# Graph attention and state-space block: key side in plain float32, key blocks of batch 0 by GpSimd, transposed own features, a new order and another form of the layer norm

## The edit

The keys (`xkv`, `wk`, `wout` and the key features `skv`) are no longer split: one float32 matmul stands for three rounded ones. The key blocks of batch 0 are written by one GpSimd multiplication with a mask; the other batches keep their transfers. The token's own features are copied to `sf` as float32 by ScalarE and added by four transposes in place of eight rounded matmuls with an identity. The layer norm is (v - mean) * rstd, without the product mean * rstd on GpSimd. The lists of calls of all engines are reordered, in the preparation and in the turns. The cut diff leaves out buffer and semaphore names, some added waits, parts of the new preparation lists, and the short turn.

```diff
 # SyncE
+            sp.wait_ge(vo_copied, 1)
+            copies_of_values(0)
             sp.wait_ge(kbd_cleared, 1)
             sp.wait_ge(kh_copied, D * KT)
-            key_blocks(0)
-            sp.wait_ge(vo_copied, 1)
-            copies_of_values(0)
+            key_blocks(1)
             sp.wait_ge(vo_stored, 16)
             value_rows(0, 1, vo_first)
...
             for b in range(1, B):
                 copies_of_values(b)
-            key_blocks(1)
             load_xT(2)
 # GpSimd
+            def key_blocks(u):
+                pool.wait_ge(s_const, 16)
+                pool.wait_ge(kh_copied, D * KT)
+                own = const[:, C_HEAD:C_HEAD + HB].unsqueeze(1).unsqueeze(3).broadcast_to([P, D * KT, HB, M])
+                pool.tensor_tensor(kbd[:, u].rearrange("p d k h m -> p (d k) h m"),
+                                   kh[:, :, u * M:(u + 1) * M].unsqueeze(2).broadcast_to([P, D * KT, HB, M]), own,
+                                   ALU.mult).then_inc(own_blocks, 1)
...
                 pool.tensor_tensor(rstd[:, k], veps[:, k], half[:], ALU.pow).then_inc(rstd_s[k], 1)
-                pool.wait_ge(rstd_s[k], u + 1)
-                pool.tensor_tensor(mrs[:, k], mv[:, k, :, 0], rstd[:, k], ALU.mult).then_inc(mrs_s[k], 1)
...
             label_weights(0)
+            key_blocks(0)
+            input_scales()
             label_weights(1)
...
+            low_part("w2")
             skip_term(0)
+            probabilities(1, 0)
+            value_blocks(1)
+            probabilities(1, 1)
             x_parts(2)
-            value_blocks(1)
-            probabilities(1, 0)
-            low_part("w2")
-            probabilities(1, 1)
 # ScalarE, a turn
+            def features_full(u):
+                waited(act, own_added, u)
+                act.wait_ge(feat_l, u + 1)
+                act.activation(sf[:], bank(feat_bank(u), KT, N), ACT.Copy).then_inc(feat_full, 1)
...
                 features_high(ua)
                 gelus(uc, 0)
-                queries(ua, 0)
+                features_full(ua)
                 gelus(uc, 1)
                 s5_input(ub)
+                queries(ua, 0)
                 queries(ua, 1)
+                additive(ua)
                 gelus(uc, 2)
-                additive(ua)
+                if un is not None:
+                    label_float(un)
                 keep_y2(uc)
                 gelus(uc, 3)
+                exponentials(ua, 0)
+                exponentials(ua, 1)
+                load_gelu_table(ub)
+                transposed(ua, 0)
+                mlp_output(uc)
+                transposed(ua, 1)
                 if un is not None:
                     tokens_high(un)
-                exponentials(ua, 0)
-                exponentials(ua, 1)
-                transposed(ua, 0)
-                transposed(ua, 1)
-                mlp_output(uc)
                 mlp_input(ub)
 # TensorE
                 for k in range(KT):
-                    last = three(out, skv_h[:, k, keys_of], skv_l[:, k, keys_of], wout_h[:, k], wout_l[:, k], k == 0,
-                                 k == KT - 1)
+                    last = pe.matmul(out, skv[:, k, keys_of], wout[:, k], start=k == 0, stop=k == KT - 1,
+                                     skip_group_check=True)
...
                 pe.wait_ge(shifted_s, NT * u + NT)
+                pe.wait_ge(feat_full, u + 1)
...
-                        pe.matmul(out, sf_h[:, k, rows_t], ident_r[:], start=t == 0 and k == 0, stop=False,
-                                  skip_group_check=True)
-                        last = pe.matmul(out, sf_l[:, k, rows_t], ident_r[:], start=False, stop=False,
+                        last = pe.matmul(ps[:, FEAT, t * F + k * P:t * F + (k + 1) * P], sf[:, k, rows_t], ident,
+                                         start=t == 0 and k == 0, stop=False, is_transpose=True,
                                          skip_group_check=True)
 # TensorE, a turn
                 features(ua)
+                mlp_up(uc, 0)
                 condition_part(ua)
-                mlp_up(uc, 0)
                 mlp_up(uc, 1)
                 queries(ua, 0)
+                ln_transposes(ub, 0)
                 queries(ua, 1)
-                ln_transposes(ub, 0)
+                additive(ua)
+                s5_in(ub)
                 mlp_up(uc, 2)
-                s5_in(ub)
-                additive(ua)
+                scores(ua, 0)
                 mlp_up(uc, 3)
-                scores(ua, 0)
                 scores(ua, 1)
                 s5_out(ub)
                 mlp_down(uc, 0, ua)
+                mlp_down(uc, 1, ua)
+                mlp_down(uc, 2, ua)
                 s5_transposes(ub)
-                mlp_down(uc, 1, ua)
+                prob_transposes(ua, 0)
                 own_features(ua)
-                mlp_down(uc, 2, ua)
-                prob_transposes(ua, 0)
                 mlp_down(uc, 3, ua)
                 prob_transposes(ua, 1)
                 attend(ua, 0)
+                ln_transposes(ub, 1)
                 attend(ua, 1)
-                ln_transposes(ub, 1)
                 mlp_transposes(uc)
 # VectorE, a turn
                 nonzero(ua)
                 statistics(ub, 0)
+                aggregate(ub, 0)
                 features_low(ua)
-                aggregate(ub, 0)
-                gelu_low(uc, 0)
                 normalize(ub, 0)
                 label_biases(ua)
+                gelu_low(uc, 0)
                 gelu_low(uc, 1)
                 scan(ub)
+                gelu_low(uc, 2)
                 shift(ua, 0)
+                shift(ua, 1)
+                gelu_low(uc, 3)
+                sums(ua, 0)
                 gated(ub)
-                gelu_low(uc, 2)
-                shift(ua, 1)
-                sums(ua, 0)
                 sums(ua, 1)
-                gelu_low(uc, 3)
...
+                mlp_low(ub)
                 result(uc)
-                mlp_low(ub)
+                if un is not None:
+                    label_counts(un)
```

More of the change, by code:

```diff
@@ L67 @@
 C_BIASROW = C_ROW + P
-C_LATE = C_BIASROW + 1
+C_HEAD = C_BIASROW + 1
+C_LATE = C_HEAD + HB
 C_TIME = C_LATE
@@ L114, in constants @@
     c[64, C_BIASROW] = c[96, C_BIASROW] = 1
+    for h in range(HB):
+        c[h * G:(h + 1) * G, C_HEAD + h] = 1
     return c
@@ L201, in build @@
         sf_h, sf_l = sb("sf_h", [P, KT, N], F32R), sb("sf_l", [P, KT, N], F32R)
+        sf = sb("sf", [P, KT, N])
         qT = sb("qT", [P, D, KT, N])
@@ L266, in build @@
         s_cond, s_const_late = sem("cond_loaded"), sem("const_late_loaded")
-        split = {"wself": (wself, wself_h, wself_l), "xkv": (xkv, xkv_h, xkv_l), "wk": (wk, wk_h, wk_l),
-                 "wq": (wq, wq_h, wq_l), "wout": (wout, wout_h, wout_l), "w1": (w1, w1_h, w1_l),
+        split = {"wself": (wself, wself_h, wself_l), "wq": (wq, wq_h, wq_l), "w1": (w1, w1_h, w1_l),
                  "w2": (w2, w2_h, w2_l)}
-        loaded, high, low = ({n: sem(n + end) for n in split} for end in ("_loaded", "_high", "_low"))
+        whole = {"xkv": xkv, "wk": wk, "wout": wout, **{n: parts[0] for n, parts in split.items()}}
+        high, low = ({n: sem(n + end) for n in split} for end in ("_high", "_low"))
+        loaded = {n: sem(n + "_loaded") for n in whole}
         cleared, consts_r, cond_ready, qw_ready, kv_sums, nzkv_ready = (sem(n) for n in (
             "cleared", "consts_rounded", "cond_part_ready", "qw_ready", "kv_sums", "nzkv_ready"))
-        skv_ready, skv_hs, skv_ls, kh_ready, kh_copied = (sem(n) for n in (
-            "skv_ready", "skv_h_ready", "skv_l_ready", "kh_ready", "kh_copied"))
+        skv_ready, skv_copied, kh_ready, kh_copied = (sem(n) for n in (
+            "skv_ready", "skv_copied", "kh_ready", "kh_copied"))
         vo_ready, vo_copied, vo_stored, vo_first, vo_rest = (sem(n) for n in (
             "vo_ready", "vo_copied", "vo_stored", "vo_rows_first", "vo_rows_rest"))
-        own_added = sem("own_added")
+        own_added, own_blocks = sem("own_added"), sem("own_blocks_ready")
         kbd_cleared, bk4_ready = sem("kbd_cleared"), sem("bk4_ready")
@@ L287, in build @@
         x_high, x_low = sem("x_high"), sem("x_low")
-        row_sums, nz_ready, feat_ready, feat_h, feat_l = (sem(n) for n in (
-            "row_sums", "nz_ready", "feat_ready", "feat_h_ready", "feat_l_ready"))
+        row_sums, nz_ready, feat_ready, feat_h, feat_l, feat_full = (sem(n) for n in (
+            "row_sums", "nz_ready", "feat_ready", "feat_h_ready", "feat_l_ready", "feat_full_ready"))
         q_ready, q_copied = sem("q_ready"), sem("q_copied")
@@ L299, in build @@
         cur_a_s, cur_f_s, cur_g_s = sem("cur_a_ready"), sem("cur_f_ready"), sem("cur_g_ready")
-        stats_s, mv_s, veps_s, rstd_s, mrs_s, ln_s, lnt_ready = ([sem(f"{n}_{k}") for k in range(2)] for n in (
-            "stats_ready", "mean_var_ready", "var_eps_ready", "rstd_ready", "mean_rstd_ready", "ln_ready",
```

(162 more changed lines are left out.)

52 lines of the change are left out of this document (15 added, 37 removed).

## The program it belongs to

```python
def gat_attention(self_feat, cond_adj, label_bias, Wq, bq, Wk, bk, Wout, bout):
    kv = self_feat[:, :20]
    qh = (self_feat @ Wq.T + bq).reshape(B, N, H, dh)
    kh = (kv @ Wk.T + bk).reshape(B, 20, H, dh)
    aff = einsum('bnhd,bmhd->bnhm', qh, kh) * (1.0 / sqrt(dh))
    aff = where(cond_adj[:, :, None, :] > 0, aff, NEG) + label_bias[:, :, None, :]
    w = softmax(aff)
    out_t = einsum('bnhm,bmf->bnhf', w, kv)
    return (einsum('bnhf,hgf->bnhg', out_t, Wout) + bout...).reshape(B, N, F)
# self_feat = [v, q or 0] @ W_self.T + b_self;  x = v + relu(self_feat + attention_0 + attention_1)
y_mod = ln(x) * (1 + scale_a) + shift_a
y = x + gate_a * s5(y_mod)            # complex diagonal scan over the tokens
y_mod = (ln(y) * (1 + scale_c) + shift_c) * (1 + scale_ff) + shift_ff
out = y + gate_ff * (gelu(y_mod @ W1 + b1) @ W2 + b2)
```

## Where the time went without the edit

| what | value |
|---|---|
| median of 3 runs | 302.15 us |
| profiled execution: its own time, its span | 301.81 us, 300.0 us |
| busy: TensorE, VectorE, ScalarE, GpSimd | 257.1, 204.6, 164.8, 115.2 us |
| chain that ended last: TensorE, VectorE, SyncE's queue, ScalarE, DMA, GpSimd | 54, 16, 12, 6, 5, 3% |
| SyncE's issues of key blocks in that chain (line 368) | 5.5% of the span |
| key blocks: transfers, size, median from issue to landing | 64, 5.0 KB, 2.3 us |
| TensorE busy from 0 to 86.20 us, from 144.60 to 173.70 us (one turn) | 59.05 of 86.20, 28.07 of 29.10 us |
| granted clock, 70 to 80 us; in that turn | 0.66; 1.00 |

### Profiler output for the unedited kernel

The page is one execution under the profiler, slowest core; times in us unless marked ns, Lnnn a source line. Parts: engine busy times, 40 slices in busy tenths (PEclk is TensorE's granted clock), DMA queues, the critical chain, the costliest instruction groups (busy, mean ns, idle before and its releaser), DMA issues.

```text
span 300.0 us, 5172 instructions
## 1 busy us (share of the span) xinstructions
PE 257.1 (86%) x1902; PEld 241.3 (80%) x1902; DVE 204.6 (68%) x432; ACT 164.8 (55%) x303; POOL 115.2 (38%) x190
## 2 busy tenths in 40 slices
PE   0797898294599999999999999999999999886795
PEld 0595798283399898989898989898989898886694
DVE  1646369657666895699669867976797589649330
ACT  1635045253247818872886388538953893573381
POOL 5782034433945154506440753076207711430100
PEclk9999999877769999999999999999999999999999
DMA  6991396394003002400320032014000200010011
GB/s 213 399 384 40 76 298 224 117 275 135 2 0 102 2 0 58 115 0 2 94 79 1 21 101 55 0 37 129 6 2 0 73 1 2 1 37 0 0 37 35
DMA packets 22043, 23.68 MB, mean 79 GB/s; under 512 B 12721, under 2 KB 17330, under 8 KB 21634
## 3 DMA queue, kind: packets, MB, share of 16 engines
q1 hardware_dynamic: 21056, 22.38, 24.4%
q10 hardware_dynamic: 962, 0.98, 1.0%
HBM read 18.30 MB, written 4.72 MB: 77 GB/s over the span
## 4 chain that ended last, share of the span: by engine, by line
PE 54%; DVE 16%; SPq 12%; ACT 6%; DMA 5%; issue 3%; POOL 3%; ACTq 0%; POOLq 0%
PE ps L844 12%; PE ps L845 11%; PE ps L846 11%; SPq L368 5%; PE ps L961 5%; PE ps L932 3%; SPq L381 3%; SPq L375 3%; PE ps L974 2%; PE ps L983 2%; ACT mt L693 2%; DMA xT<-in_xT 2%; DVE bu L1306 2%; DVE bu L1316 2%; DMA vo_rows<-vo 2%
## 5 line engine op out<-in xcount | busy, mean ns | idle before, releaser
L492 POOL TENSOR_TENSOR soft<-soft,srec 128x640 f32<-128x640 f32 x16 | 23.0, 1457 | 67.6 <-DVE srec L1271 67.5
L844 PE MATMUL ps<-gl_h,w_h 128*128 128x256 f32 x128 | 38.3, 300 | 2.9 <-DVE soft L1263 2.3
L844 PE MATMUL ps<-m_h,w_h 128*128 128x256 f32 x128 | 37.6, 294 | 2.3 <-DVE m_l L1338 2.3
L846 PE MATMUL ps<-gl_h,w_l 128*128 128x256 f32 x128 | 36.1, 282 | 0.0
L845 PE MATMUL ps<-gl_l,w_h 128*128 128x256 f32 x128 | 36.1, 282 | 0.0
L846 PE MATMUL ps<-m_h,w_l 128*128 128x256 f32 x128 | 36.1, 282 | 0.0
L845 PE MATMUL ps<-m_l,w_h 128*128 128x256 f32 x128 | 36.0, 281 | 0.0
L1343 DVE TENSOR_TENSOR gl_l<-late,gl_h 128x512 fp32r<-128x512 f32 x32 | 23.3, 731 | 13.8 <-ACT gl_h L709 13.8
L674 ACT ACTIVATE pT<-ps 128x640 f32<-128x640 f32 x16 | 11.3, 705 | 37.7 <-PE ps L932 37.7
L706 ACT ACTIVATE late<-ps,small 128x256 f32<-128x256 f32 x64 | 26.9, 476 | 3.4 <-PE ps L846 2.9
L844 PEld LDWEIGHTS ps<-gl_h,w_h 128*128 128x128 f32 x128 | 24.3, 190 | 5.3 <-DVE soft L1263 4.3
(11 more groups left out here) (228 smaller groups left out, 748.4 us busy)
## 6 DMA issues: line engine op xcount, KB each, us to landing
adj<-in_adj SPq DMA_DIRECT2D x8, 440.0 KB, 3.5
vo<-ln SPq DMA_DIRECT2D x8, 320.0 KB
xT<-in_xT SPq DMA_DIRECT2D x8, 256.0 KB, 2.8
late<-in_wmod SPq DMA_DIRECT2D x1, 2048.0 KB, 11.2
x<-in_x SPq DMA_DIRECT2D x8, 256.0 KB, 3.9
stage<-in_w SPq DMA_DIRECT2D x2, 1024.0 KB, 6.7
out<-res SPq DMA_DIRECT2D x8, 256.0 KB, 3.8
vo_rows<-vo SPq DMA_DIRECT2D x4, 392.0 KB, 4.8
```

What stands on the lines that cost most here:

```text
L492: pool.tensor_tensor(soft[:, t], soft[:, t], srec[:, t].unsqueeze(2).broadcast_to([P, D * H, M]), ALU.mult).then_inc(probs_ready, 1)
L844: pe.matmul(out, wh, xh, start=first, stop=False, skip_group_check=True)
L846: return pe.matmul(out, wl, xh, start=False, stop=last, skip_group_check=True)
```

## On the chip

Run time went down by 6.5%.

The changed kernel takes 282.06 us (median of 4 runs, 281.16 to 282.52) against 301.41 us for the kernel before beside it: ratio 0.9353, 95% interval 0.9302 to 0.9403. The profiled execution has a span of 280.2 us, 19.8 us less than the 300.0 us of before.

| stretch | before, us | after, us | difference | predicted |
|---|---|---|---|---|
| preparation, to the first turn | 85.90 | 75.86 | -10.04 | -12 |
| six full turns | 260.60 - 85.90 = 174.70 | 241.26 - 75.86 = 165.40 | -9.30 | -3.6 |
| the short turns | 300.0 - 260.60 = 39.40 | 280.2 - 241.26 = 38.94 | -0.46 | -0.4 |

The account below looks back on a forecast made before the run. Queue chains were taken to bound the 86 us preparation, TensorE's work and waits the six turns. 302.15 - 12 - 3.6 - 0.4 = 286.15, say 286 us; 277 to 296 us in 8 of 10 cases.

Parts of the forecast that it names:

- the split of w2: Preparation: GpSimd's 4.51 us low part of w2, ahead of a probability TensorE needs, moved out of the way; 3 us less.
- Preparation: Before the first turn, 86 us bound by chains through the queues: about 12 us less.
- the eight transfers of key blocks: Preparation, SyncE's queue: batch 0's eight key-block transfers give way to one GpSimd product; 6 us less.
- the earlier values: Preparation: key side without splits, one matmul for three, so values are ready earlier and SyncE's queue moves up; 3 us.
- Turns: Six full turns of about 29.1 us, bound by TensorE's work and waits: 0.6 us net less each, 3.6 us over six.
- the own features: Each turn on TensorE: four transposes (0.36 us) replace eight matmuls (0.84 us); 0.48 us less.
- the wait for the mask: Each turn: TensorE's wait for the nonzero mask, up to 0.6 us, should go with the new order.
- new waits for the queries: Each turn: queries have one block of matmuls fewer to hide the features' split; offsets savings, no separate size.
- one more copy on ScalarE: Each turn: ScalarE gets an added copy, counted against the savings; no separate size.
- The short turns: Layer norm loses one small GpSimd step, worth some tenths where its chain is open at the end: 0.4 us.
- The way to the other side: Turns: queries, scores and token split wait on ScalarE 2.7 us a turn, giving 308 us; slower by over 1%: 0.06.

## Review

### Why the prediction was right

**The main cause.** The kernel went from 301.41 to 282.06 us through two gains of like size. The change with the largest price is the new order of the turns: with the work of the new kernel but the four turn lists of the old one, the kernel took 293.21 us, and each steady turn 28.90 us in place of 27.43 us. The other gain is the preparation, 10.04 us shorter (the first turn starts at 75.86 us, not 85.90 us): the queue sends the first copy of values 5.31 us earlier, and behind the first layer norm neither key blocks nor the rows of values nor the split of w2 hold TensorE up any more.

**Preparation, predicted 12 us, measured 10.04 us: near in size, but not made up of the terms as they were counted.** It was to be 6 us for the eight transfers of key blocks, 3 us for the earlier values and 3 us for the split of w2. Put back one at a time in the new kernel, they start the first turn later by 7.75, 3.89 and 4.95 us. So each matters, but that sums to 16.6 us, more than the 10.04 us that was gained: these are prices on the path of the new kernel, and the lower clock of TensorE is in all three (with the transfers back the first keys take 2.36 us in place of 1.28 us, with the splits back matmuls start 0.21 us apart in place of 0.12 us until 22.8 us, and with the late split the clock makes 2.2 us of the delay). For the earlier values the size came out, but the reason given, the splits, is only a small part: with them back TensorE waits 0.83 us for them.

In the old kernel the key blocks held the first copy of values up by only 0.63 us (the values were ready at 29.45 us, the copy went out at 30.08 us); without plain float32 their removal would have brought that copy little there, which no run shows by itself. Together they brought the first copy from 30.08 to 24.77 us. Then 2.97 us were given back: the key blocks of batch 1 moved ahead of the other seven copies, which start 10.78 us behind the first (35.55 - 24.77) where it had been 7.81 us (37.89 - 30.08). The copies are read out of the layer norm's buffer, so their landing, at 54.14 us, releases the first layer norm, and this took 3.01 us in place of 0.73 us. So it ends at 57.18 us, only 0.71 us earlier than before, and 9.3 of the 10.04 us arise behind it. There the old kernel waited for the key blocks of batch 1 (5.36 us on TensorE), which took the queue 11.21 us behind the seven copies and 6.32 us in their new place, then for the rows of values until 68.40 us and for the split of w2 until 79.65 us. The forecast had no term for the move of the key blocks of batch 1, and no run put them back, so what that move alone brings stays open.

**Turns, predicted 0.6 us each, 3.6 us in all; measured 9.3 us, 1.67 us in a steady turn: the step that failed.** The forecast took 0.48 us for the own features and up to 0.6 us for the wait for the mask, and then set nearly half of that against new waits for the queries and for one more copy on ScalarE. Those came out small: the queries start 0.39 us behind the row before them where matmuls without a wait start 0.12 us apart, 0.27 us a turn, and TensorE's idle time in a turn fell from 1.03 to 0.33 us although ScalarE is busy 19.83 us in place of 19.25 us. And it priced the order by the wait for the mask alone. The wait for the shifted scores fell from 0.46 to 0.2 us, and three waits too short to be listed, for the input of the state-space layer, its gated output and the first probability, about 0.8 us together, fell away; I had no term for any of these. So the order is worth 1.47 us a turn: with equal work, TensorE's idle time is 0.75 us less (1.08 to 0.33 us) and its busy time, in which the short waits are counted, 0.65 us less (27.72 to 27.07 us by the windows of one turn). That the total missed by only 4 us is in part luck: the preparation was counted 2 us too high and the turns 5.7 us too low.

**Own features, predicted 0.48 us a turn: right, but only in the new order.** With eight rounded matmuls in place of the four transposes the turn is 0.46 us longer (27.89 against 27.43 us). In the old order the transposes and the lighter layer norm together brought only 0.20 us (29.10 to 28.90 us): most of the rest went into a wait for the first probability, 0.24 us, that the kernel before did not have.

**The short turns, predicted 0.4 us, measured 0.46 us.** No run was spent on them.

**The way to the other side,** new waits on ScalarE of 2.7 us a turn, did not come. The run with TensorE's list alone in the old order, 323.03 us, shows that it was no idle fear: with lists that do not match a turn takes 34.2 us.

### What to carry to other kernels

Price a new order by all waits of the bound engine in one turn, also those that are too short to leave idle time and show only in how far apart its instructions start, and put the order of all engines to the test together: one old list among new ones was slower than four old ones. When several costs stand behind each other in a queue that works in order, ask for each what the next release is without it; the prices of putting them back one by one do not add up to the gain. When a run delays TensorE, look at its clock before the whole delay is put down to what was changed. Work saved on the bound engine counts in full only once the waits behind it are gone.

### What the runs showed of the hardware that was not expected

A vector instruction can stand behind a GpSimd one that touches none of its data. The first layer norm of the preparation, two VectorE instructions from and to SBUF, took 3.01 us together while GpSimd's split of w2 ran from 52.21 us for 4.50 us; the first of the two lasted 2.70 us and ended at 56.87 us, 0.16 us after GpSimd. With the split of w2 elsewhere the two took 0.73 us.

```profile
54.17 3.01 DVE L1312 TENSOR_SCALAR ln<-y,mv,rstd 128x256 f32<-128x256 f32 x2 [3.11 <-DMA vo<-ln]
```

is the row of VectorE's timeline in the kernel after, and

```profile
54.63 0.73 DVE L1312 TENSOR_SCALAR ln<-y,mv,rstd 128x256 f32<-128x256 f32 x2 [3.09 <-DMA vo<-ln]
```

the one with the split late. The Trainium skill, "SBUF — State Buffer", section "SBUF: two separate sides", says that VectorE and GpSimd share a pair of ports as an exclusive lock, for which a VectorE instruction stands in when it runs in a two-port mode or has two SBUF inputs, and whose loser fully blocks until the other instruction is over. The trace agrees, by the 0.16 us; in which mode this one ran, no run shows.

A plain float32 matmul of the key side is no cheap one. The trace records each as two entries: four products of 160 columns are eight entries and hold TensorE for about 1.1 us, 0.27 us a product, while twelve rounded matmuls for the same four products started 0.11 us apart, 0.33 us a product. The values, with 512 columns, even took longer: entries 0.43 us apart, 0.86 us a product, against three rounded matmuls 0.23 us apart, 0.69 us. So TensorE's own work there hardly explains why the values come earlier; with the splits put back the first copy of values goes out 3.93 us later, most of it because matmuls start 0.21 us apart in place of 0.12 us until 22.8 us. The Trainium skill, "FP8 and Floating Point Precision", section "TensorE Precision Notes", gives true float32 four passes through the array; by it 160 columns at 2.4 GHz are an estimated 0.27 us, and the trace agrees with its 0.27 us.
